# Two graph layers on one core: six small constant products per batch added to TensorE's program in the second layer

## What was changed

TensorE's program gets a helper that issues products of two constants, the identity and the row 0 to 127, each 128x128, into a part of bank 7 of PSUM that nothing reads. Six of them stand in each of the 59 turns of the second layer's loop: one after the third quarter of the destination scores, two after the turning of the weights, one ahead of the product that spreads the running maxima, and two ahead of the third quarter of the sums. No semaphore, operand or order of any other instruction is changed.

```diff
             halves_at = {}
 
+            def keep_busy(n):
+                for _ in range(n):
+                    t.matmul(ps[:, 7, 2 * P:3 * P], lhsT=ident[:, :], rhs=iota_row[:, :], start=True, stop=True)
+
             def batch(i):
                 h = i % 2
                 p, c, a, o, ahead = is_batch(i + 1), is_batch(i), is_batch(i - 1), is_batch(i - 2), is_batch(i + 2)
                 if p:
                     destination_scores(i + 1, 2)
+                keep_busy(1)
                 if a:
                     t.wait_ge(exps, i)
                     if i >= 2:
                         t.wait_ge(msgs, 4 * i - 4)
                     t.transpose(ps[:, 4, 0:P], e_row, ident[:, :]).then_inc(w_turned, 1)
+                keep_busy(2)
                 if c:
                     t.wait_ge(zl_made, i + 1)
                     t.transpose(ps[:, 7, 0:P], z_c[h].rearrange("p k h -> p (k h)"), ident[:, :]).then_inc(turned, 1)
```

## What the kernel has to compute

```python
def _L0_gnn_ref(vertex_features, edge_index, w0, w1):
    w0_features = vertex_features @ w0
    w1_features = vertex_features @ w1
    dst, src = (edge_index[0], edge_index[1])
    messages = w1_features[src]
    neighbours = jax.ops.segment_sum(messages, dst, num_segments=vertex_features.shape[0])
    return jax.nn.relu(w0_features + neighbours)

def _L1_gnn_ref(x, W, attn_src, attn_dst, edge_index, edge_type):
    h_all = jnp.einsum('nf,rof->rno', x, W).reshape(r, n, h, d)
    src, dst = (edge_index[0], edge_index[1])
    h_src = h_all[edge_type, src]
    h_dst = h_all[edge_type, dst]
    scores = jnp.einsum('ehd,hd->eh', h_src, attn_src) + jnp.einsum('ehd,hd->eh', h_dst, attn_dst)
    scores = jnp.where(scores > 0, scores, NEG_SLOPE * scores)
    amax = jnp.maximum(jax.ops.segment_max(scores, dst, num_segments=n), 0.0)
    w = jnp.exp(scores - amax[dst])
    denom = jax.ops.segment_sum(w, dst, num_segments=n) + 1e-12
    w = w / denom[dst]
    msg = h_src * w[..., None]
    out = jax.ops.segment_sum(msg, dst, num_segments=n)
    return out.reshape(n, h * d)
...
x = _layernorm(x + _L0_gnn_ref(x, edge_index, L0_gnn_w0, L0_gnn_w1), axis=-1)
x = _layernorm(x + _L1_gnn_ref(x, L1_gnn_W, L1_gnn_attn_src, L1_gnn_attn_dst, edge_index, edge_type_8), axis=-1)
```

## Baseline

| what | value |
| --- | --- |
| time, median of 3 runs | 3309.74 us (3297.12 to 3315.03) |
| profiled execution, its own time | 3286.69 us |
| its span in the profile | 3284.9 us |
| TensorE busy, whole span | 2505.3 us (76%) |
| GpSimd / VectorE / ScalarE busy, whole span | 2002.9 (61%) / 1996.7 (61%) / 1733.7 us (53%) |
| granted TensorE clock, mean over the span | 0.840 |

### Profiler output for the unedited kernel

How to read it: one execution, slowest core, us unless ns; L and a number is a source line. 1 busy time by engine, 2 the same in 40 slices (tenths; PEclk the granted TensorE clock), 3 DMA queues, 4 the chain that set the end, 5 groups by cost and what they waited for, 6 DMA issues and landing times.

```text
span 3284.9 us, 40110 instructions
## 1 busy us (share of the span) xinstructions
PE 2505.3 (76%) x10667; PEld 1843.0 (56%) x10667; DVE 1996.7 (61%) x4092; ACT 1733.7 (53%) x3755; POOL 2002.9 (61%) x1879
## 2 busy tenths in 40 slices
PE   7889967999999899999985377666666766677750
PEld 4578845666666666666653255455454555455530
DVE  9755635655545555555551377666666766677787
ACT  4444543655656565555552355555555555555542
POOL 0165666767767777777743566666666666666614
PEclk8787787999999999999997577877777777777785
DMA  4200044575444444444453344444434444444414
GB/s 126 75 1 1 1 146 106 134 208 162 144 142 150 143 136 145 139 151 139 141 124 130 102 119 122 124 118 122 119 115 115 129 118 114 121 125 119 125 40 129
DMA packets 177747, 387.60 MB, mean 118 GB/s; under 512 B 42637, under 2 KB 106835, under 8 KB 171010
## 3 DMA queue, kind: packets, MB, share of 16 engines
q0 software_dynamic: 83888, 233.09, 25.6%
q1 hardware_dynamic: 86594, 99.05, 9.9%
q10 hardware_dynamic: 7056, 52.99, 4.2%
HBM read 302.96 MB, written 82.03 MB: 117 GB/s over the span
## 4 chain that ended last, share of the span: by engine, by line
PE 55%; DVE 14%; another core or an unknown queue 11%; issue 11%; ACT 5%; POOL 2%; DVEq 2%; DMA 1%; SPq 0%; ACTq 0%; POOLq 0%
PE ps L1580 22%; PE ps L1618 9%; PE ps L1680 9%; PE ps L1545 5%; DVE nodes L792 4%; PE ps L1665 4%; PE ps L1494 2%; DVE nodes L676 2%; DVE region L781 2%; ACT region L1412 2%; POOL region L1171 1%; PE ps L1553 1%; ACT region L1405 1%; ACT region L1408 1%
## 5 line engine op out<-in xcount | busy, mean ns | idle before, releaser
L1224 POOL DMA_INDIRECT region<-ha_d,idx_t x880 | 896.1, 1018 | 515.7 <-issue 244.5
L1182 POOL DMA_INDIRECT region<-y_d,edge_z x856 | 875.9, 1023 | 372.5 <-issue 236.0
L676 DVE TENSOR_TENSOR nodes<-ps,nodes 128x512 f32 x856 | 592.1, 692 | 596.1 <-PE ps L1580 317.8
L1580 PE MATMUL ps<-region 128*128 128x256 f32 x3424 | 831.2, 394 | 127.3 <-DVE nodes L676 59.1
L1580 PEld LDWEIGHTS ps<-region 128*128 128x128 f32 x3424 | 653.1, 196 | 338.0 <-issue 198.3
L1680 PE MATMUL ps<-region 128*128 128x264 f32 x1760 | 626.8, 498 | 187.6 <-DVE nodes L792 97.7
L1680 PEld LDWEIGHTS ps<-region 128*128 128x128 f32 x1760 | 380.8, 240 | 344.7 <-issue 106.3
L792 DVE TENSOR_TENSOR nodes<-ps,nodes 128x264 f32 x880 | 375.1, 426 | 317.9 <-remote 228.4
L1665 PE MATMUL ps<-edge_z,region 128*128 x1760 | 288.8, 319 | 262.2 <-ACT region L1408 180.9
L1665 PEld LDWEIGHTS ps<-edge_z,region 128*128 128x128 f32 x1760 | 272.4, 234 | 323.1 <-issue 317.5
L1342 ACT ACTIVATE region<-iota_n,edge_z 128x256 f32<-128x256 f32 x856 | 364.7, 500 | 74.3 <-PE ps L1580 52.4
(11 more groups left out here) (233 smaller groups left out, 2283.1 us busy)
## 6 DMA issues: line engine op xcount, KB each, us to landing
ha_d<-region ACTq DMA_DIRECT2D x49, 1056.0 KB
region<-near_d SPq DMA_DIRECT2D x55, 512.0 KB
region<-ha_d,idx_t POOLq DMA_INDIRECT x880
region<-y_d,edge_z POOLq DMA_INDIRECT x856
edge_z<-level_d SPq DMA_DIRECT2D x55, 136.0 KB
kl_d<-region SPq DMA_DIRECT2D x8, 903.0 KB
edge_z<-kl_d SPq DMA_DIRECT2D x55, 129.0 KB
y_d<-edge_z SPq DMA_DIRECT2D x25, 256.0 KB, 3.2
```

Source lines behind the costliest of these rows:

```text
L676: v.tensor_tensor(into, ps[:, u, :], into, ALU.add).then_inc(added0, 1)
L1182: g.indirect_dma_start(rows0[c % RING][:, u, :], None, y_d, bass.IndirectOffsetOnAxis(ap=y_idx[:, k:k + 1], axis=0), bounds_check=node_bou ...
L1224: g.indirect_dma_start(rows[s][:, k, :], None, ha_rows, bass.IndirectOffsetOnAxis(ap=idx_t[:, B * b + k:B * b + k + 1], axis=0), bounds_ch ...
L1580: mm = t.matmul(ps[:, u, h * D:(h + 1) * D], lhsT=sel0[c % SEL][:, u, h * P:(h + 1) * P], rhs=rows0[c % RING][:, u, :], start=True, stop=True)
```

## Forecast, written ahead of the run

No engine was taken as full in the second layer, GpSimd's gathers being nearest. 17 us of delay more and 33 us from the clock less gave 16 us less, 3294 us, within 3235 to 3345 us.

## Measured

Slower: a run takes 0.97% more time than it did.

The changed kernel took 3336.28 us (3331.06 to 3350.43) against 3310.7 us (3294.13 to 3315.03) of the kernel before, medians of six runs each: ratio 1.0097, 95% interval 1.0063 to 1.013. It is slower by 1%, where the forecast was 0.5% faster.

A forecast was written before the change was run, and what follows sets the result against it.

The forecast's parts named there:

- Step 1: TensorE, second layer: 354 added products at 300 ns each, about 106 us in all, 1.8 us a batch.
- Step 2: TensorE, second layer: most added products fill idle time before waits; a sixth, some 17 us, delays the end.
- Step 3: TensorE's clock, second layer: held through short gaps, sums and scores a tenth shorter, 1.5 us a batch; 33 us back.
- four tenths: Second layer's loop: the part of the 1.5 us a batch that shortens it, 0.6 us a batch over 55 batches.
- The caution about the long gaps: TensorE's long waits: one or two products of 0.3 us against 4 us of emptiness should not hold the clock.
- Step 4: GpSimd's gathers: issue and execution stay; only their waits for the sums, 76 us in 1100 us, can shrink.
- The strongest way to the other side: Second layer: clock still falls in every long gap, products delay sums; half of 106 us shows, 3360 us; slower had 0.24.
- An equal price for each product: Follow-up rival, TensorE: each product stands ahead of sums freeing gather buffers; four cost 0.65%, two 0.3%; no chance given.
- The length of TensorE's program: Follow-up rival, TensorE: more instructions to load and dispatch cost 0.6 to 1.0%, even with shorter products; no chance given.

## Review

### Why the prediction was wrong

**What decided.** The kernel took 3336.28 us against 3310.7 us, 0.97% more (0.63% to 1.30%), where 0.5% less was forecast. The raised clock gave back 0.2 us a batch and not 1.5 us. And the place of the products decided what they cost: most of the loss comes with the two constant products between TensorE's two transposes of a turn, that of the weights and that of the scores, for which ScalarE's copies wait. With only these two of the six the kernel took 3338.21 us against 3310.55 us, 0.78% more (0.44% to 1.12%); all six, measured again, cost 0.73% (0.41% to 1.04%). The two products ahead of the third quarter of the sums, alone, cost nothing: -0.42% (-0.79% to -0.05%) at first and -0.07% (-0.45% to 0.31%) when measured again. One run fits less well: the pair together with the two single products cost only 0.36% (0.02% to 0.71%), on a chip on which the kernel before ran some 25 us faster. Against the last two alone on the same chip, though, these four took 30.6 us more (3297.84 against 3267.24 us), and the pair alone took 30.4 us more than the last two alone on theirs (3338.21 against 3307.8 us).

**How it shows, and what does not.** Without products between them the transposes start as little as 0.11 us apart, with the pair of full ones never less than 0.55 us. In every trace with products between them ScalarE waited 47 to 78 us in 1100 us at its copy of the turned scores, in every one without 11 to 19 us. The batch grew from 24.72 to 25.14 us, and from the first to the last turning of the weights the kernel took 26.3 us more. That the delay of this one transpose carries the loss is not shown. With all six the whole growth of the wait at the scores' copy, 56 us, comes back as a shorter wait at the copy just ahead (with the pair alone the two together rose from 207 to 224 us). The mean distance of the transposes was 1.2 to 1.5 us with the last two alone, which cost nothing, and 1.25 us with the pair. VectorE's wait at its scan of the levels grew from 12 to 47 us with all six, but to 23 and 29 us with the last two alone as well.

**Step 1, the time of the added products: mis-sized.** The forecast took 300 ns for one, 106 us in all. But 300 ns was the mean of one record, and a float32 product is two: the row it came from had 32 records in eight batches, for two products a batch. Measured were 151 us of busy time.

**Step 2, a sixth of it as delay, 17 us: the wrong kind of term.** The delay was reckoned as a share of TensorE's time, the same for every place. But two products cost 0.78% in one place and nothing in the other, and six products of 8 columns by 8 cost 1.02% (0.73% to 1.32%) and twelve short bf16 ones 0.81% (0.53% to 1.10%), as much as the full ones. Two measured things shrink less than the products, or work against the small ones. The transposes stayed at least 0.44 us apart with the 8 by 8 ones (0.55 us with the full ones), whose matmuls are recorded with 170 ns against 275 ns. And the small ones did not raise the clock: it stayed at 0.77, against 0.79 and 0.80 with the full six, so that the sums were slower with them (508 ns a matmul against 494 and 490 ns). How much of the loss either makes was not tried. The Trainium skill, TensorE: Matmul & The Clock Gate, section Single matmul latency, states for a single bf16 matmul of full size, with N output columns, a latency of (398 + N) / 2.4 ns at full clock. As an estimate from it, 8 columns would take 169 ns and 128 columns 219 ns, and the traces have a median of 170 ns for the 8 by 8 ones, though these are float32, and 219 ns for the bf16 ones. The profile models the ends of matmuls, so this agreement is not an independent measurement; the starts, 0.44 and 0.55 us apart, are.

**Step 3, the clock: the step that turned the sign.** With 33 us given back the forecast was a gain, without them a loss of 17 us. The forecast was that the products hold the clock through short gaps, shorten 15 us of sums and scores a batch by a tenth, 1.5 us, and so give back 33 us. The mean granted clock went only from 0.77 to 0.79, and the matmuls of the sums and scores together from 737.7 us in 44.5 batches to 717.3 us in 43.75, that is from 16.6 to 16.4 us of busy time a batch: 0.2 us instead of 1.5. The share of this that was to reach the loop, four tenths, stood on no row. The caution about the long gaps was right and should have weighed more, though the stretch that it was read from was a wait for VectorE and not for the one-hots. In a long wait for the one-hots (8.51 us in the trace after) the products run ahead of the wait and not inside it; from 2504 to 2510 us in that trace TensorE did nothing, its clock fell to 0.5, and it was at 0.5 when the work came back. The Trainium skill, TensorE: Matmul & The Clock Gate, section What's actually happening, calls the throttled state the default that activity releases; the trace agrees, with 0.50 in the first full stretch after that gap. Twice as many products raised the clock to 0.82 and the matmuls of the sums to 476 ns from 500, and the kernel was still 1.12% (0.55% to 1.69%) slower.

**Step 4, fewer waits of the gathers: it went the other way.** GpSimd's wait for sums was to shrink below 76 us in 1100 us, and that was to shorten the loop; it grew to 93 us. Where it did shrink, with the last two products alone, to 33 and 41 us, GpSimd waited longer for releases that the trace does not name (129 and 125 us against 104 us), and the time did not change. The strongest way to the other side named in the forecast, that the clock still falls in each long gap and the products only delay, is what came, with half the loss it gave, but with another place: the products just ahead of the sums that free the gathers' buffers cost nothing, those between the transposes did.

**The rivals.** An equal price for each product falls with the two places (0.78% against nothing for two each). The length of TensorE's program as such isn't it either, as the same eight instructions a turn cost 0.78% in one place and nothing in the other. A place in the longest gap doesn't help: with all six just ahead of the last quarter of the destination scores the kernel took 0.59% (0.29% to 0.90%) more at a clock of 0.80 to 0.81. There the waits at the scores' copy (13 us) and at the level scan (9 us) stayed short, and VectorE's wait for its rescaling, whose product follows, rose from 56 to 92 us. So a place without any product between the transposes costs too. In this kernel as in the changed one the wait that grew is for a result which TensorE now makes behind the added products; that it carries the loss is not shown.

**What stays open.** By which wait the delay behind the pair reaches the end; what the two single products cost, which never ran alone; why products of a sixteenth of the size in both directions cost as much as full ones, and how much of that is the clock that they do not raise; and why the losses of the parts do not add up.

### What to carry to other kernels

The price of filler products goes by their place and not by their busy time: two cost 0.78% in one place and nothing in another, although other engines wait for the results behind either. Look up who waits for the instruction behind each place, and measure each place alone. Don't count on a smaller filler to be much cheaper. In this kernel, a clock that falls in gaps of several us isn't held by products that run before the gap begins: read the clock in the stretches after the gap, and price the gain from the groups at either level, not from the rise in the busy share. And check how many records one product makes before its mean is used as its price.

### What the runs showed of the hardware that was not expected

Small products are not short: 170 ns is recorded for a matmul of 8 columns against 275 ns for a float32 one of 128 columns, and the starts of the transposes around two of them were at least 0.44 us apart, against 0.55 us.

The long gap that was read in each kernel is, for much of its length, no lack of work. From the kernel before:

```profile
2494.59 1.26 ACT L1412 ACTIVATE region<-iota_row,local_t 128x128 f32<-128x128 f32 x4
...
2495.68 0.28 PE L1694 MATMUL ps<-ident,edge_z 128*128 128x128 f32 x1
2495.79 0.27 PE L1697 MATMUL ps<-ident,region 128*128 128x128 f32 x1
2495.90 2.12 PE L1680 MATMUL ps<-region 128*128 128x264 f32 x8
...
2504.44 0.27 ACT L1428 COPY region<-ps 128x128 f32<-128x128 f32 x1 [8.59 <-remote]
2504.60 0.27 ACT L1432 COPY edge_z<-ps 128x128 f32<-128x128 f32 x1
2504.63 0.43 DVE L792 TENSOR_TENSOR nodes<-ps,nodes 128x264 f32 x1 [6.64 <-remote]
```

The copy at L1428 needs only the transpose at L1694, which the trace shows as done at 2495.96 us; it started 8.5 us later, and VectorE's sum, whose product was done by about 2498 us, at 2504.63 us. The recorded semaphore updates of TensorE's products came together, at 2504.42 to 2504.62 us. TensorE's ends are modelled, so either its work or the news of it was late. The Trainium skill, Perfetto Trace Analysis, section Tensor Engine Instruction (MATMUL, LD_WEIGHTS), says that the end is estimated and the update follows once PSUM has acknowledged the write. Waits that the trace puts down to "remote" at L792 were 207.5 us in 1100 us before and 168.1 us after. What holds these updates up, and how much of the loop's time hangs on it, was not tried.
